# Layer 3 of a graph network: each group's rows turned back in its own round, the last group by matmuls instead of a scatter

**Profiler page.** How to read it: one execution, slowest core, us unless ns; L and a number is a source line. 1 busy time by engine, 2 the same in 40 slices (tenths; PEclk the granted TensorE clock), 3 DMA queues, 4 the chain that set the end, 5 groups by cost and what they waited for, 6 DMA issues and landing times.

```text
span 1010.9 us, 10745 instructions
## 1 busy us (share of the span) xinstructions
PE 530.7 (53%) x3908; PEld 462.6 (46%) x3908; DVE 468.8 (46%) x1510; ACT 258.1 (26%) x410; POOL 580.6 (57%) x662
## 2 busy tenths in 40 slices
PE   2548699789488766124527003141216044686693
PEld 0215368678487756124527003131115044686693
DVE  5347763974851533466483506062442014343621
ACT  4757553642100320000000001010102023414151
POOL 4104777275373007777777377777761777777602
PEclk9868869969669777657667555555556557596877
DMA  9999996842121002232332112222221222232301
GB/s 363 413 429 417 406 406 237 323 117 42 41 49 31 22 22 48 52 75 54 73 74 54 46 52 52 75 67 60 73 47 32 53 55 54 54 74 53 71 4 42
DMA packets 36985, 119.05 MB, mean 118 GB/s; under 512 B 10680, under 2 KB 22720, under 8 KB 32576
## 3 DMA queue, kind: packets, MB, share of 16 engines
q1 hardware_dynamic: 17664, 79.29, 19.8%
q0 software_dynamic: 18688, 38.83, 17.4%
q10 hardware_dynamic: 576, 0.20, 0.1%
HBM read 107.67 MB, written 10.60 MB: 117 GB/s over the span
## 4 chain that ended last, share of the span: by engine, by line
POOL 32%; PE 30%; DVE 16%; issue 13%; DMA 7%; ACT 2%; SPq 0%; DVEq 0%; ACTq 0%; POOLq 0%
POOL big L603 20%; POOL work L603 12%; PE bank L898 7%; DMA work<-in_adj_dram 5%; PE bank L1026 4%; PE bank L931 4%; PE bank L864 4%; PE bank L961 3%; PE bank L829 3%; DVE sel_mem L1278 2%; PE bank L908 2%; PE bank L876 2%; DVE work L1456 1%; DVE sel_mem L1198 1%; DVE moments L1392 1%
## 5 line engine op out<-in xcount | busy, mean ns | idle before, releaser
L603 POOL DMA_INDIRECT big<-table,index x348 | 340.7, 979 | 295.1 <-issue 104.2
L603 POOL DMA_INDIRECT work<-table,index x212 | 200.5, 946 | 64.6 <-issue 64.6
L693 ACT ACTIVATE work<-work 128x4096 bf16<-128x4096 uint32 x32 | 115.7, 3614 | 72.6 <-PE bank L829 38.4
L678 ACT ACTIVATE deviation<-variance 128x5 f32<-128x5 f32 (+2 forms) x32 | 6.6, 206 | 419.4 <-DVE variance L1397 419.4
L993 PE MATMUL bank<-ranked,sel_mem 128*128 128x128 f32 x512 | 66.2, 298 | 87.2 <-DVE sel_mem L1446 87.2
L993 PEld LDWEIGHTS bank<-ranked,sel_mem 128*128 128x128 f32 x512 | 65.5, 214 | 88.2 <-DVE sel_mem L1446 88.2
L829 PE MATMUL bank<-work,fold_w 128*128 128x512 bf16 x256 | 77.1, 456 | 0.0
L982 PE MATMUL bank<-big,to_row 128*128 128x128 f32 x88 | 17.2, 381 | 87.6 <-DMA big<-table,index 73.7
L898 PE MATMUL bank<-big,shifts 128*128 128x128 f32 (+1 forms) x324 | 61.0, 363 | 0.0
L1456 DVE TENSOR_REDUCE big<-big 128x128 f32<-128x896 f32 (+5 forms) x24 | 31.2, 1299 | 62.1 <-DMA big<-table,index 61.6
L864 PE MATMUL bank<-score,shifts 128*128 128x1 f32 x176 | 35.8, 336 | 43.6 <-DVE score L1326 43.6
(11 more groups left out here) (221 smaller groups left out, 949.2 us busy)
## 6 DMA issues: line engine op xcount, KB each, us to landing
work<-in_adj_dram SPq DMA_DIRECT2D x32, 2048.0 KB, 12.2
big<-table,index POOLq DMA_INDIRECT x348, 2.6
work<-table,index POOLq DMA_INDIRECT x212, 2.5
table<-record SPq DMA_DIRECT2D x1, 2112.0 KB, 16.4
table<-ranked SPq DMA_DIRECT2D x8, 258.0 KB, 4.6
sel_mem<-in_x_dram SPq DMA_DIRECT2D x1, 2048.0 KB, 9.2
out_dram<-ranked SPq DMA_DIRECT2D x6, 256.0 KB, 2.4
table<-work SPq DMA_DIRECT2D x4, 325.0 KB, 2.4
```

The source lines that it names most:

```text
L603: pool.indirect_dma_start(out=got[:, slot, :], out_offset=None, in_=table, in_offset=bass.IndirectOffsetOnAxis(ap=ap, axis=0)).then_inc(la ...
L693: nc.scalar.activation(mask_buf[t % 2], adj_buf[t % 3].bitcast(U32), ACT.Copy, accum_out=row_sum[:, t:t + 1]).then_inc(masked, 1)
```

**Timings so far.**

| | us |
|---|---|
| time, median of 3 runs (lowest, highest) | 1011.49 (1009.36, 1013.87) |
| the profiled execution, its time and its span | 1012.58, 1010.9 |
| busy in the span: PE, DVE, ACT, POOL | 530.7, 468.8, 258.1, 580.6 |
| L1026 PE, 384 matmul instructions (3 groups), busy | 43.4 |
| waits in 820 to 1011: L1303 DVE for the gathers of groups 0 and 1 | 47.3, 2 times |
| waits in 820 to 1011: L1278 DVE for the matmuls of L1026 | 13.1, 2 times |
| stores of `ranked` to the output, issue to landing | 2.4 |
| scatters of the last group, x8, issue to landing | 2.3 |

**Reference program.**

```python
x = _layernorm(x + _L0_gnn_ref(adj, x, L0_gnn_attn), axis=-1)
x = _layernorm(x + _L1_gnn_ref(x, adj), axis=-1)
x = _layernorm(x + _L2_gnn_ref(x, adj), axis=-1)
x = _layernorm(x + _L3_gnn_ref(x, adj, L3_gnn_W, L3_gnn_a), axis=-1)

def _L3_gnn_ref(x, adj, W, a):
    h = x @ W
    e = leaky_relu(s_src[:, None] + s_dst[None, :])      # h @ a[:128], h @ a[128:]
    attention = softmax(where(adj > 0, e, -9e15), axis=1)
    return attention @ h
```

**Change tried.** The turn of group g is moved from after the sums of group g + 1 to after those of group g, for groups 0 to 2. The comparisons that write `turn3` move with it: group 0's are made before the loop, those of group g + 1 after group g is normalised, once the matmuls of group g have read the buffer. The last group is turned by the same matmuls, chunks 3 to 7 first and then chunks 0 to 2; its two halves are copied by ScalarE and VectorE and stored by plain DMAs. The scatter and its list of rows are left out. Within a turn the order of the matmuls is changed: chunks outside, rows inside.

```diff
 # SyncE
-                for g in range(G - 1):
+                for g in range(G):
                     for j in range(HALVES):
                         t0 = g * GT + j * HT
-                        sp.wait_ge(home_copied, g * HALVES + j + 1)
+                        if g == G - 1 and j:
+                            sp.wait_ge(last_home_copied, 1)
+                        else:
+                            sp.wait_ge(home_copied, g * HALVES + j + 1)
                         sp.dma_start(out_rows[:, t0:t0 + HT, :], ranked[:, t0:t0 + HT, 0:F]).then_inc(out_written, 16)
-                sp.wait_ge(out_written, 16 * (G - 1) * HALVES)
+                sp.wait_ge(out_written, 16 * G * HALVES)
 # GpSimd
-                def scatter(c):
-                    s = (G - 1) * GT + c
-                    pool.indirect_dma_start(out=out, out_offset=bass.IndirectOffsetOnAxis(ap=out_index[:, c:c + 1], axis=0),
-                                            in_=record[:, s, 0:F], in_offset=None).then_inc(out_scattered, 16)
-
-                pool.wait_ge(normed_act, act_norms(3, G - 1))
-                for c in range(CUT, GT):
-                    scatter(c)
-                pool.wait_ge(normed_dve, dve_norms(3, G - 1))
-                for c in range(CUT):
-                    scatter(c)
-                pool.wait_ge(out_scattered, 16 * GT)
 # ScalarE
                 def bring_home(g):
-                    for j in range(HALVES):
+                    for j in range(1 if g == G - 1 else HALVES):
...
                     root(3, g, 1, 0, CUT)
-                    if g:
-                        bring_home(g - 1)
+                    bring_home(g)
 # TensorE
-                def bring_home(g):
+                def bring_home(g, lo, hi):
                     pe.wait_ge(turn3_made, g + 1)
+                    if hi == GT:
+                        pe.wait_ge(normed_act, act_norms(3, g))
+                    if lo == 0:
+                        pe.wait_ge(normed_dve, dve_norms(3, g))
                     for j in range(HALVES):
-                        if g:
+                        if g and hi == GT:
                             pe.wait_ge(home_copied, (g - 1) * HALVES + j + 1)
-                        for i in range(HT):
-                            for c in range(GT):
+                        for c in range(hi - 1, lo - 1, -1):
+                            for i in range(HT):
                                 last = mm(ps_nat[j][:, i * F:(i + 1) * F], turn3[j][:, c, i * P:(i + 1) * P], record[:, g * GT + c, 0:F],
-                                          start=(c == 0), stop=(c == GT - 1))
-                        last.then_inc(home, 1)
+                                          start=(c == GT - 1 and i == 0), stop=(c == 0 and i == HT - 1))
+                        if lo == 0:
+                            last.then_inc(home, 1)
...
                     sums(G + 1 + g, W3)
-                    if g:
-                        pe.wait_ge(normed_act, act_norms(3, g - 1))
-                        pe.wait_ge(normed_dve, dve_norms(3, g - 1))
-                        bring_home(g - 1)
+                    if g < G - 1:
+                        bring_home(g, 0, GT)
                 sums(2 * G + 1, W3)
+                bring_home(G - 1, CUT, GT)
+                bring_home(G - 1, 0, CUT)
 # VectorE
+                turn_rows3(0)
                 for g in range(G):
...
                     if g < G - 1:
-                        turn_rows3(g)
+                        turn_rows3(g + 1)
+                t0 = (G - 1) * GT + HT
+                dve.wait_ge(home, G * HALVES)
+                V.tensor_copy(ranked[:, t0:t0 + HT, 0:F], ps_nat[1][:, :].rearrange("p (t f) -> p t f", t=HT)).then_inc(last_home_copied, 1)
```

More of the change, by code:

```diff
@@ L242, in gnn_kernel @@
         index2 = sb("index2", [P, G, SPARE_SLOT], I32)
-        out_index = sb("out_index", [P, GT], I32)
         pack_index = sb("pack_index", [P, G, NPACK], I32)
@@ L403, in gnn_kernel @@
         home_copied = sem("home_copied")
+        last_home_copied = sem("last_home_copied")
         out_written = sem("out_written")
-        out_scattered = sem("out_scattered")
         DENSE = {}
@@ L1216, in index_rows @@
                 do(V.scalar_tensor_tensor(row_id[:, 0, g, :], ps_perm[:, :, D_TILE], float(P), rest[:, 0, GT:2 * GT], ALU.mult, ALU.add)); after()
-                if g == G - 1:
-                    do(V.tensor_scalar(rest[:, 0, 2 * GT:3 * GT], rest[:, 0, GT:2 * GT], float(T), float(g * GT), ALU.mult, ALU.add)); after()
-                    do(V.tensor_tensor(out_index[:, :], ps_perm[:, :, D_TILE], rest[:, 0, 2 * GT:3 * GT], ALU.add))
                 do(V.tensor_single_scalar(no_nbr[:, g:g + 1], ps_perm[:, 0, D_DEG:D_DEG + 1], 0.0, op=ALU.is_equal))
```

**Predicted.** A serial round of 52.8 us against 45.0 of gather bounds layer 3, losing 24 us; with late sums, group 3's turn, copy, store and 6.7 the span ends at 1036.3, shift 25.4 on 1011.5; forecast 1036.5 us, 8 in 10 within 1028 to 1042.

**Effect.** The kernel now needs 2.5% more time.

| | before | after |
|---|---|---|
| time, median (lowest, highest), us | 1012.68 (1009.36, 1015.19) | 1038.37 (1036.77, 1040.63) |
| ratio, 95% interval | | 1.0249 (1.0214 to 1.0284) |
| the profiled execution, its time and its span | 1012.58, 1010.9 | 1039.85, 1038.1 |
| PE busy in the span | 530.7 | 547.3 |
| turn matmuls: busy, number of instructions | 43.4, 384 | 64.7, 512 |

The kernel before has four runs here, one more than in the table ahead. The kernel became 25.7 us slower. The two waits of VectorE show how it happened: before, it waited for the gathers of two groups, and after for group 0 alone. From group 1 on the rows lay ready and compute was late. (The wait for group 0 fell as well, from 41.9 to 28.8 us, because the comparisons of group 0 are now made within it.)

What follows compares the result with a forecast made beforehand.

Steps and rivals of the forecast that it cites:

- The size of a round: Layer 3, groups 0 to 2: sums, normalise, turn and comparisons in series, 52.8 us against 45.0 of gather; 24 us lost.
- The late sums: Last batch of group 3: rows scaled near 1012, 27.9 us after group 3's first score; sums end some 0.5 us later.
- The tail behind the turn: After group 3's turn ends at 1026.6: copy 0.6 and store 2.4 to 1029.6, then 6.7 to the end, 1036.3.
- The 6.7: End of span: time from the old last scatter's landing by 1004.2 to the span's end, kept unchanged.
- +0.3 of turn: Group 3's turn behind the late sums: 128 matmuls, again 14.3 us, ending at 1026.6.
- -3.5 of start: Start of layer 3's rounds: the first begins as before, at 824.4, and is about 1 us longer.
- The strongest way to the other side: Layer 3: gather still sets the pace, hiding turn and comparisons; about 1006 us; faster by over 0.5% got 0.05.
- the 36 "descriptors" at 1.25 us: Layer 3's gather: 36 at 1.25 us each bring one group every 45.0 us.

**Why the prediction was right, and which terms missed.**

The main cause: the new order put the normalise of a group between its sums and its turn, and left the next group's comparisons waiting for that turn, so that layer 3's first three groups went round in 55.1 us each (165.3 / 3) instead of the 45 at which the gathers deliver them. Before, sums, turn and comparisons alone made a loop of 45.0; the new order added 8.1 us of normalise to it and 2.2 us to the turn. With the new order alone, and the scatter kept, the kernel took 1037.55 us against 1011.39. With the last group's matmuls alone it took 1013.99, which cannot be told from before (ratio 1.0003, 0.9969 to 1.0036). The changed kernel with a second buffer, so that comparisons and turn overlap, took 1016.21 instead of 1038.37.

- **Forecast slower, 1036.5 us, 1028 to 1042; measured 1038.37.** Direction, range and mechanism held: sums, normalise, turn and comparisons in series, above the gather's pace.
- **The size of a round was too small.** The prediction made it 20.0 + 7.8 + 14.3 + 10.7 = 52.8 us; the three rounds took 56.0, 55.2 and 54.2. Sums (19.6 to 20.7), normalise (7.9 to 8.1) and comparisons (10.7) were right. The mis-sized term is the turn: it was taken at the old 14.31 us and measured 16.4 to 16.9. In the old kernel the turn followed the sums without a gap; in the new one TensorE waited 8 us for the normalise, and the granted clock was 0.50 (1.2 GHz) for the first 3.1 us of the turn of group 1. With TensorE filled by spare matmuls through that wait the clock stayed at 1.00 and the turn took 14.53 us. The Trainium skill, in "TensorE: Matmul & The Clock Gate", section "Loop structure matters more than you think", shows a wait between matmuls letting TensorE's clock fall to half rate; the trace agrees, with 0.50 after 8 us of waiting. Over three turns this was 7.0 us too little, and over the three rounds, with the other pieces, 6.3.
- **The late sums, the last batch of group 3 (its chunks 0 to 2), were put some 28.3 us behind group 3's first score; they ended 31.0 behind it** (1017.86 - 986.84). The prediction let them end 0.5 us behind the scaling of their rows, and they ended 3.3 behind it. Without the turn of group 2 ahead of them TensorE had idled 9.7 us, and the ten instructions took 3.75 us at a clock of 0.50, against 1.75 before. Even with 1.75 they would have ended some 1.3 us behind the scaling (an estimate from these starts and durations), so 0.5 was too short at either clock. Together that was 2.7 too little.
- **The tail behind the turn was too long.** Copy 0.6, store 2.4 and 6.7 to the end made 9.7; from the end of the turn to the end of the span it was 5.6. The 6.7 had been measured behind a scatter of GpSimd and was carried over to a plain store. That was 4.1 too much. The profiled execution also came to layer 3 some 3.5 us sooner than the one before, which no term foresaw; it is not shown to belong to the change, as three other kernels with the new order (scatter kept, second buffer, spare matmuls) had their first scores placed at 826.80, 827.62 and 827.29, within 1.1 us of the kernel before (827.85).
- **These misses cancelled:** +6.3 of rounds, +2.7 of late sums, +0.3 of turn, -4.1 of tail, -3.5 of start is +1.7, and 1036.3 + 1.7 is the span of 1038.0 that was seen (1038.1). Without the two negative ones the sum would have been 1045.6 in the span, some 1046 in time (an estimate), outside the range. That the total came out right was in part luck.
- **The strongest way to the other side** was that the gathers still set the pace, for about 1006 us. They did not: in the changed kernel VectorE waited for gathers once, for group 0. With two buffers it waited for them again, but the small matmuls that unpack the next group's scores ran on TensorE behind the turn, and each of the last two rounds took 47.4 us.
- **A word:** the 36 "descriptors" at 1.25 us are 36 indirect gather instructions of GpSimd, each for 128 rows; the pace of 45.0 us stands.

**What to carry to other kernels.**

When work is pulled forward into its own round, write down the round as a loop through every engine, with the order in which each engine takes its work and every buffer that is written again: here the lag of one group was what took the normalise out of the loop, and a buffer read by one engine and rewritten by another put two engines in series. A second buffer gave back 22 of the 26 us. A duration taken from a place where TensorE had no gap was too short here for the same matmuls behind a gap, so read the granted clock of the stretch that you copy from, and ask whether TensorE will wait ahead of the stretch that you copy to.

**What the runs showed of the hardware.**

- The same 128 instructions took 14.31 us behind other matmuls and 16.4 to 16.9 us behind 8 us of waiting; with spare matmuls in the wait they took 14.53. In the profiles the three rounds became 5.3 us shorter, although TensorE did more; whether the whole kernel gained is not settled, with medians 4.3 us apart and runs that overlap.
- The end of this kernel depended on how its last bytes leave: 9.0 us from the last scatter's issue to the end of the span, both before (1001.9 to 1010.9) and with the new order and the scatter kept (1028.8 to 1037.8), but 4.9, 3.2, 3.1 and 3.1 us from the last copy to the end where a plain store ended it (changed kernel, last group alone by matmuls, second buffer, spare matmuls). The two last plain stores of the changed kernel took 3.5 and 4.2 us to land, where the median of all its stores was 2.9.
